# A message-passing kernel on one core: first loads over two queues, diagonals on ScalarE, memset in pieces, loads a pair ahead

## The chip, the core and the metric

The kernel runs on one core of a Trainium2 chip. The metric is device time in microseconds (us) of one execution; the time before is the median of three runs. All data is float32 or int32.

## What is computed

A graph layer on 3,125 nodes with 160 features each (64 scalars, 32 vectors of three components) and 103,125 edges sorted by their target node. Each edge has 4 attributes and 64 scalars. Per edge a small two-layer network turns the 64 scalars into 224 weights; these are multiplied with the projected features of the source node, gathered by index, and with the attributes; the messages are summed over the edges of each target. A second projection, gates and a layer norm with the residual follow. The reference, cut down:

```python
h_s = s @ lin1_ws * a * _inv(S_IN)
h_v = einsum('nci,cd->ndi', v, lin1_wv) * a[:, :, None] * _inv(V_IN)
w = silu(edge_scalars @ fc_w1 * _inv(R)) @ fc_w2 * _inv(FC_HID)
w1, w2, w3, w4, w5 = split(w, [64, 128, 160, 192], axis=-1)
es, ev = h_s[edge_src], h_v[edge_src]
m_s1 = w1 * es * e0
m_s2 = w4 * einsum('eci,ei->ec', ev, e1) * _inv(3)
m_v1 = (w2 * es)[:, :, None] * e1[:, None, :]
m_v2 = w3[:, :, None] * ev * e0[:, :, None]
m_v3 = w5[:, :, None] * cross(ev, e1[:, None, :]) * _inv(2)
agg_s, agg_v = segment_sum(mid_s, edge_dst), segment_sum(mid_v, edge_dst)
# linear maps of agg and of the node's own features, then the gates
out = layernorm(x + concat([silu(pre_s[:, :64]), sigmoid(pre_s[:, 64:]) * pre_v]))
```

## The kernel before, in words

Each engine has a program of its own (five blocks in `build`), and semaphores tie them together. Waits are written as counts. Nothing is scheduled by a planner: the order on each queue is the order in the text.

**Opening.** SyncE (`sync`, L256) issues the first loads on one queue in this order: projection weights, x parts 0 and 1 (each part is one load of `xa` and one of `xb`, `load_x`, L261), `dst_units` (L269; 116 rows, one per unit of 896 edges, with the target of each edge), x parts 2 and 3, MLP weights, `dst_tiles` (L273), output weights, attributes of the first pair. The x parts begin at node tiles 0, 4, 10 and 17 of 25 (`X_SPLIT`, L172). GpSimd (L333) fills `ones`, the zero rows of `xb`, the identity and an iota, and then zeroes all of `sums_v` in one memset of 19,200 columns (L343). TensorE (L689) warms up on `ones`, then projects the 25 node tiles to h (L702 to L718) in four PSUM banks; ScalarE scales each into SBUF (L386) and stores the h table to DRAM in three parts (L392; `TABLE_SPLIT` = 0, 11, 21, 25). VectorE (L438) scales the first weights, waits for `dst_units`, takes minimum and maximum of each unit (L462, L463), works out how many windows of 32 nodes a unit spans (L464 to L467) and lays starts and counts on two diagonals (L470, L471). Ahead of node tile 12 (`UNIT_ROWS_AFTER`, L694) TensorE multiplies the diagonals with ones (L709), which gives every partition the whole row. VectorE turns this into the loop counts (L474 to L481) and sets `s_ctl`, on which the loops of SyncE, GpSimd, ScalarE and TensorE wait. It then makes `rel`, scales the output weights and zeroes `sums_1` (L514).

**Loop.** There are 58 pairs of units, 14 tiles of 128 edges a pair; with these data each pair takes one pass. In a trip GpSimd gathers the h rows of 14 tiles by indirect DMA (L363), each when its slot is free; the first gather waits for all three table stores. TensorE runs the hidden layer for the next trip in two halves (L728), the MLP's second layer (L738), sums of messages by a selector matrix (L754) and transposes (L768, L771). VectorE makes the one-hot (L563), the selector (L576), the products (L537, L546) and adds the sums to the accumulators (L591). SyncE (L280 to L302) loads the edge scalars when a hidden half has been read, the indices when products are done, and then the attributes of the next pair.

**End.** Behind the loop SyncE loads edges once more, then x into the free rows of the accumulators (L309 to L311: `sums_1` and three times `sums_v`, 2,000 KB), and only then waits for the last products (L313) and loads the rows of x for the residual (L314, L319). TensorE waits for the accumulators and for the four x loads (L806) and computes 25 output tiles (L819); ScalarE makes the gates (L424), VectorE the residual and its statistics (L661 to L675), GpSimd and VectorE normalise (L250), SyncE stores.

Of the kernel before, what the change touches and what calls it, by code (L numbers as in the profile page):

```python
# [83 lines left out]
def build(nc, xa_d, xb_d, x_d, src_d, dst_tiles_d, dst_units_d, attr_d, edges_d, node_d, weights_d, out_d, n_nodes, n_edges):  # L84
    node_tiles = math.ceil((n_nodes + 1) / P)
    NN = node_tiles * P
    n_units = dst_units_d.shape[0]
    pairs = n_units // 2
# [14 lines left out]
    attr = sb("attr", [P, (pairs + 1) * PAIR_ATTR])  # L103
    rel = sb("rel", [P, pairs * SLOTS])
    dst_tiles = sb("dst_tiles", [P, pairs * SLOTS], I32)
    dst_units = sb("dst_units", [n_units, UNIT], I32)
# [8 lines left out]
    lo = sb("lo", [n_units, 1])  # L115
    hi = sb("hi", [n_units, 1])
    span = sb("span", [n_units, 1], I32)
    span_windows = sb("span_windows", [n_units, 1], I32)
    passes = sb("passes", [n_units, 1])
# [33 lines left out]
    eps = sb("eps", [P, 1])  # L153
    gate_sb = small[:, 0:2 * O_S].rearrange("p (s c) -> p s c", s=2)
# [38 lines left out]
    s_table = sem("table_stored")  # L193
    s_diag = sem("unit_diagonals_made")
# [41 lines left out]
    WARM_UP = 8  # L236

# [15 lines left out]
    with nc.Block() as block:  # L253

        @block.sync
        def _(sp):  # L256
# [20 lines left out]
            sp.wait_ge(s_ctl, 1)  # L277
            with sp.register("sync_iteration") as reg:
                sp.reg_mov(reg, 0)
                with sp.Fori(0, pairs) as v:  # L280
                    n = passes_of(sp, v)
                    with sp.Fori(0, n):
                        it = counted(sp, reg)
                        for half, (a, b) in enumerate(HALVES):

                            sp.wait_ge(s_hid_mm, it * 2 + (half + 1))
                            sp.dma_start(edges[:, a:b],
                                         edges_d[bass.ds(v, 1), :, a:b].rearrange("a p n -> (a p) n"))\
                              .then_inc(s_edges[half], 16)
                        for q, (a, b) in enumerate(INDEX_COLS):  # L290


                            sp.wait_ge(s_prod, it * NG + 2 * (q + 1))
                            sp.dma_start(index[q][:, :],
# [610 lines left out]
```

## Time and profile before

| what | us |
|---|---|
| median of three runs | 1131.07 (1130.45 to 1136.98) |
| the profiled execution, its own time | 1133.19 |
| its span in the trace | 1131.4 |
| busy: TensorE, VectorE, GpSimd, ScalarE | 1052.9, 843.5, 809.2, 153.1 |
| granted TensorE clock over the span | 0.979 of full speed |

Times within the trace count from the start of the span. PE is TensorE, PEld its weight load, DVE VectorE, ACT ScalarE, POOL GpSimd, SP SyncE; a trailing q marks the engine's sequencer, which issues DMAs. "idle before" is the time in which the engine stood still ahead of the instructions of a line, and the name behind the arrow is what ended it. The full clock is 2.4 GHz, half of it 1.2.

### The profile page before, as it was taken

To read this page: it belongs to the slowest core of one execution; us is meant where nothing else is said; L and a number is where in the kernel's file an instruction comes from. 1 tells how busy PE (TensorE), PEld (TensorE's weight loads), DVE (VectorE), ACT (ScalarE), POOL (GpSimd) and SP (SyncE) were. 2 spreads that over 40 slices of the span, in tenths; PEclk is the share of its full clock that TensorE was granted. 3 is DMA by queue.
4 is the path that set the end of the run, shared out by engine and by line. 5 is a ranking of instruction groups with operands and counts; after the bars stand their busy time and mean duration, and the time that the engine had idled before them with its cause. 6 is when DMAs were issued, how large, how long until landed. Compare 5 with 4: busy or idle time off the path is not lost.

```text
span 1131.4 us, 21893 instructions
## 1 busy us (share of the span) xinstructions
PE 1052.9 (93%) x4432; PEld 575.0 (51%) x4432; DVE 843.5 (75%) x2469; ACT 153.1 (14%) x296; POOL 809.2 (72%) x843
## 2 busy tenths in 40 slices
PE   6899999999999999999999999999999999999694
PEld 6454554444544545445454454544545445444394
DVE  4687777777877778787787777877777778777375
ACT  3211111110111101111111111011111101111022
POOL 6677777777777777777777777777777777777123
PEclk8899999999999999999999999999999999999797
DMA  6433333333333333334333343333433434334502
GB/s 180 109 99 100 82 101 85 98 100 83 101 86 97 99 84 99 97 86 102 83 100 101 82 101 83 100 99 84 99 85 98 101 82 101 88 95 120 128 2 71
DMA packets 109214, 107.25 MB, mean 95 GB/s; under 512 B 57334, under 2 KB 87584, under 8 KB 109044
## 3 DMA queue, kind: packets, MB, share of 16 engines
q0 software_dynamic: 38880, 66.14, 24.2%
q1 hardware_dynamic: 66932, 38.93, 13.0%
q10 hardware_dynamic: 3392, 2.06, 0.6%
q8 instruction: 4, 0.07, 0.0%
q14 instruction: 6, 0.05, 0.0%
HBM read 103.01 MB, written 4.05 MB: 95 GB/s over the span
## 4 chain that ended last, share of the span: by engine, by line
issue 34%; POOL 34%; DMA 16%; DVE 6%; PE 5%; POOLq 3%; DVEq 2%; SPq 0%; ACT 0%
POOL arena L363 33%; DMA arena<-h_table,index 13%; PE bank L819 3%; DVE arena L546 3%; DMA index<-src_dram 2%; POOLq L230 1%; PE bank L754 1%; DMA dst_units<-dst_units_dram 1%; DVE selector L576 1%; DVE arena L537 1%; POOL arena L250 1%; DVE sums_v L591 1%; POOLq L356 1%; DVEq L591 1%; POOLq L371 0%
## 5 line engine op out<-in xcount | busy, mean ns | idle before, releaser
L363 POOL DMA_INDIRECT arena<-h_table,index x812 | 772.1, 951 | 260.3 <-issue 234.3
L754 PE MATMUL bank<-arena,selector 128*128 128x416 f32 x1624 | 636.2, 526 | 48.5 <-DVE arena L546 48.5
L754 PEld LDWEIGHTS bank<-arena,selector 128*128 128x128 f32 x1624 | 290.6, 190 | 301.1 <-issue 166.1
L546 DVE TENSOR_TENSOR arena<-bank,arena 128x288 f32<-128x288 f32 x812 | 334.7, 448 | 0.0
L537 DVE TENSOR_TENSOR arena<-bank,arena 128x256 f32<-128x256 f32 x464 | 181.2, 391 | 161.3 <-DMA arena<-h_table,index 153.0
L738 PE MATMUL bank<-weights,hidden 64*128 64x224 f32 x1632 | 218.4, 380 | 0.0
L738 PEld LDWEIGHTS bank<-weights,hidden 64*128 64x128 f32 x1632 | 137.5, 187 | 149.5 <-issue 110.8
L401 ACT ACTIVATE hidden<-bank 128x512 f32<-128x512 f32 x118 | 64.2, 544 | 621.3 <-PE bank L728 621.3
L591 DVE TENSOR_TENSOR sums_v<-bank,sums_v 64x96 f32 x590 | 139.7, 252 | 6.4
L576 DVE TENSOR_TENSOR selector<-arena,attr 128x1024 f32<-128x1024 f32 x116 | 126.2, 1088 | 19.8 <-PE bank L754 17.8
L728 PE MATMUL bank<-edges,weights 128*128 128x512 f32 x236 | 116.8, 577 | 2.0 <-ACT hidden L401 2.0
L416 ACT ACTIVATE arena<-bank 128x416 f32<-128x416 f32 x116 | 60.0, 517 | 290.8 <-PE bank L754 280.8
L563 DVE TENSOR_TENSOR arena<-iota,rel 128x256 f32<-128x256 f32 x116 | 44.8, 387 | 57.2 <-issue 57.2
L728 PEld LDWEIGHTS bank<-edges,weights 128*128 128x128 f32 x236 | 36.7, 189 | 43.2 <-issue 42.9
L771 PE MATMUL bank<-ident,arena 128*96 128x128 f32 x354 | 57.9, 273 | 0.0
L250 POOL TENSOR_SCALAR arena<-arena,moments,std 128x160 f32<-128x160 f32 x19 | 17.4, 925 | 51.6 <-DVE std L681 51.6
L819 PE MATMUL bank<-weights,sums_v 96*128 96x128 f32 (+2 forms) x300 | 42.5, 294 | 0.0
L771 PEld LDWEIGHTS bank<-ident,arena 128*96 128x96 f32 x354 | 40.9, 127 | 0.0
L819 PEld LDWEIGHTS bank<-weights,sums_v 128*128 128x128 f32 (+1 forms) x300 | 40.5, 202 | 0.0
L768 PE MATMUL bank<-ident,arena 128*128 128x128 f32 x118 | 38.8, 329 | 0.4 <-DVE sums_v L591 0.3
L768 PEld LDWEIGHTS bank<-ident,arena 128*128 128x128 f32 x118 | 16.4, 139 | 33.6 <-issue 21.0
L591 DVE TENSOR_TENSOR sums<-bank,sums 64x32 f32 x118 | 20.5, 174 | 6.0 <-PE bank L771 5.9
(57 smaller groups left out, 192.5 us busy)
## 6 DMA issues: line engine op xcount, KB each, us to landing
edges<-edges_dram SPq DMA_DIRECT2D x59, 256.0 KB, 2.8
arena<-h_table,index POOLq DMA_INDIRECT x812, 2.6
edges<-edges_dram SPq DMA_DIRECT2D x59, 192.0 KB
index<-src_dram SPq DMA_DIRECT2D x174, 2.0 KB, 1.6
attr<-attr_dram SPq DMA_DIRECT2D x59, 28.0 KB
arena<-x_dram SPq DMA_DIRECT2D x1, 1120.0 KB, 5.7
index<-src_dram SPq DMA_DIRECT2D x58, 1.0 KB
h_table<-arena ACTq DMA_DIRECT2D x1, 880.0 KB, 5.1
```

The lines of the kernel that those rows point to most:

```text
L363: pool.indirect_dma_start(out=gathered[0:rows, j, :], out_offset=None, in_=table, in_offset=bass.IndirectOffsetOnAxis(ap=index[g // 2][0:r ...
L401: nc.scalar.activation(hidden[:, a:b], hidden_ps[:, 0:b - a], ACT.Silu, scale=1 / math.sqrt(HID))\
L416: nc.scalar.activation(sums_sb[:, u, :], sums_ps[u][:, 0:PROD], ACT.Copy)\
L537: nc.vector.tensor_tensor(products[:, g, 0:n, 0:2 * S_CH].rearrange("p t (a c) -> p t a c", a=2), wv[:, :, 0:2 * S_CH].rearrange("p t (a c ...
L546: last = nc.vector.tensor_tensor(products[:, g, k, 2 * S_CH:].rearrange("p (i a c) -> p i a c", i=3, a=3), kinds, ev, ALU.mult)
L576: nc.vector.tensor_tensor(selector[:, a * P:(a + n) * P].rearrange("p (j k n) -> p j k n", k=COMP, n=WINDOW), hot.rearrange("p j (k n) -> ...
L591: return nc.vector.tensor_tensor(acc, ps, acc, ALU.add)
L728: nc.tensor.matmul(hidden_ps[:, 0:b - a], w_of((0, P), C_W1, P), edges[:, a:b], start=True, stop=True)\
L738: last = nc.tensor.matmul(w_ps[(2 * q + ab) % 4][:, k * W_COLS:(k + 1) * W_COLS], hidden[r, t * P:(t + 1) * P], w_of((r.start, r.stop), C_ ...
L754: last = nc.tensor.matmul(sums_ps[ab][:, 0:PROD], selector[:, j * P:(j + 1) * P], products[:, g, k, :], start=(t == 0), stop=(t == TILES - 1))
L771: last = nc.tensor.transpose(to[0:3 * V_CH, (i + 1) * P:(i + 2) * P], sums_sb[:, u, c0:c0 + 3 * V_CH], ident[:, :])
L819: last = nc.tensor.matmul(o[:, col:col + width], sums[t], w_of((0, sums[t].shape[0]), TERM_AT[t], width), start=(t == 0), stop=(t == len(T ...
```

## The change

- **Queues.** SyncE issues: projection weights, all four x parts, MLP weights, the edge scalars and indices of the first pair, the attributes of the first pair, output weights, and the attributes of the second pair. `dst_units`, padded to 128 rows, and `dst_tiles` go to ScalarE's queue behind `node_attr`.
- **Diagonals.** ScalarE makes both ahead of its h tile 12, once VectorE has the spans. TensorE multiplies them ahead of tile 16 instead of 12. ScalarE runs one small activation first.
- **Memset.** `sums_v` is zeroed in twelve pieces, two by VectorE and ten by GpSimd; VectorE zeroes `sums_1` ahead of its wait for `dst_units`.
- **Loop loads.** A trip of SyncE's loop loads for the following pair; its number is worked out in registers. Attributes are loaded two pairs ahead. The last trip loads a row of zeros past the end. The x loads for the accumulators come behind the loop as before, but the loop's last index load now waits for the last products.

```diff
@@ SyncE
             load_weights(0)
-            load_x(0)
-            load_x(1)
-            sp.dma_start(dst_units[:, :], dst_units_d).then_inc(s_dstu, 16)
-            load_x(2)
-            load_x(3)
+            for k in range(len(X_SPLIT) - 1):
+                load_x(k)
             load_weights(1)
-            sp.dma_start(dst_tiles[:, :], dst_tiles_d).then_inc(s_dstt, 16)
+            for half in range(len(HALVES)):
+                load_edges(half, 0)
+            for q in range(len(INDEX_COLS)):
+                load_index(q, 0)
+            sp.dma_start(attr[:, 0:PAIR_ATTR], attr_d[:, 0:PAIR_ATTR]).then_inc(s_attr, 16)
             load_weights(2)
-            sp.dma_start(attr[:, 0:PAIR_ATTR], attr_d[:, 0:PAIR_ATTR]).then_inc(s_attr, 16)
-
+
+            sp.wait_ge(s_attr, 16)
+            sp.dma_start(attr[:, PAIR_ATTR:2 * PAIR_ATTR], attr_d[:, PAIR_ATTR:2 * PAIR_ATTR]).then_inc(s_attr, 16)
             sp.wait_ge(s_ctl, 1)
...
-                sp.reg_mov(reg, 0)
+                sp.reg_mov(reg, 1)
                 with sp.Fori(0, pairs) as v:
                     n = passes_of(sp, v)
-                    with sp.Fori(0, n):
-                        it = counted(sp, reg)
-                        for half, (a, b) in enumerate(HALVES):
-
+                    with sp.Fori(0, n) as j:
+                        it = sp.snap(reg, min_val=1, max_val=pairs * max_passes)
+                        sp.reg_alu(next_pair, v + (j + 1) // n, pairs, ALU.min)
+                        following = sp.snap(next_pair, min_val=0, max_val=pairs)
+                        for half in range(len(HALVES)):
                             sp.wait_ge(s_hid_mm, it * 2 + (half + 1))
...
+                            load_edges(half, following)
+                        for q in range(len(INDEX_COLS)):
                             sp.wait_ge(s_prod, it * NG + 2 * (q + 1))
...
+                            load_index(q, following)
                         sp.reg_add(reg, reg, 1)
 
-                    c = bass.ds((v + 1) * PAIR_ATTR, PAIR_ATTR)
-
-                    sp.wait_ge(s_attr, v * 16 + 16)
+                    c = bass.ds((v + 2) * PAIR_ATTR, PAIR_ATTR)
+
+                    sp.wait_ge(s_attr, v * 16 + 32)
                     sp.dma_start(attr[:, c], attr_d[:, c]).then_inc(s_attr, 16)
 
-                it = counted(sp, reg)
-                for half, (a, b) in enumerate(HALVES):
-                    sp.wait_ge(s_hid_mm, it * 2 + (half + 1))
-                    sp.dma_start(edges[:, a:b], edges_d[pairs - 1, :, a:b]).then_inc(s_edges[half], 16)
-
...
-                sp.wait_ge(s_prod, it * NG + NG)
+                sp.wait_ge(s_prod, it * NG)
...
-                sp.wait_ge(s_agg, it * NG + NG)
+                sp.wait_ge(s_agg, it * NG)
@@ GpSimd
-            pool.memset(sums_v[0:3 * V_CH, :], 0.0).then_inc(s_zeroed, 1)
+            for i in range(2, 12):
+                pool.memset(sums_v[0:3 * V_CH, i * NN // 2:(i + 1) * NN // 2], 0.0).then_inc(s_zeroed, 1)
@@ ScalarE
             act.dma_start(node_attr[:, :], node_d).then_inc(s_nodes, 16)
+            act.dma_start(dst_units[:, :], dst_units_d).then_inc(s_dstu, 16)
+            act.dma_start(dst_tiles[:, :], dst_tiles_d).then_inc(s_dstt, 16)
+            act.wait_ge(s_ones, 1)
+            nc.scalar.activation(warm[:, :], ones[:, 0:1], ACT.Copy)
             act.wait_ge(s_nodes, 16)
 
             for i in range(node_tiles):
+                if i == DIAGONALS_AT:
+                    act.wait_ge(s_const, 3)
+                    act.wait_ge(s_spans, 1)
+                    eye = ident[0:n_units, 0:n_units]
+                    nc.scalar.activation(diag[:, 0:n_units], eye, ACT.Copy, scale=lo[0:n_units, 0:1])
+                    nc.scalar.activation(diag[:, n_units:], eye, ACT.Copy, scale=passes[0:n_units, 0:1])\
+                      .then_inc(s_diag, 1)
@@ VectorE
+            nc.vector.memset(sums_1[0:S_CH, :], 0.0).then_inc(s_zeroed, 1)
+            for i in range(2):
+                nc.vector.memset(sums_v[0:3 * V_CH, i * NN // 2:(i + 1) * NN // 2], 0.0).then_inc(s_zeroed, 1)
             dve.wait_ge(s_dstu, 16)
...
-            dve.wait_ge(s_const, 3)
-            eye = ident[0:n_units, 0:n_units]
-            nc.vector.tensor_scalar(diag[:, 0:n_units], eye, lo[:, 0:1], None, ALU.mult)
-            nc.vector.tensor_scalar(diag[:, n_units:], eye, passes[:, 0:1], None, ALU.mult).then_inc(s_diag, 1)
+            dve.sem_inc(s_spans, 1)
...
-            nc.vector.memset(sums_1[0:S_CH, :], 0.0).then_inc(s_zeroed, 1)
@@ TensorE
-            UNIT_ROWS_AFTER = node_tiles // 2
+            UNIT_ROWS_AFTER = 2 * node_tiles // 3
@@ host
+    dst_u = np.full((P, UNIT), n, dst_p.dtype)
+    dst_u[:2 * pairs] = dst_p.reshape(pairs * 2, UNIT)
```

## Rows read from the trace of the kernel before

**Rows 1.** The page: its costliest group, and one line of its DMA issues.

```profile
L363 POOL DMA_INDIRECT arena<-h_table,index x812 | 772.1, 951 | 260.3 <-issue 234.3
...
edges<-edges_dram SPq DMA_DIRECT2D x59, 256.0 KB, 2.8
```

**Rows 2.** Timeline of the opening: start us, us, engine, line, operation, tiles, [idle before].

```profile
4.49 16.09 POOL L343 MEMSET sums_v<- 96x19200 f32 x1
...
15.87 0.71 PE L715 MATMUL bank<-weights,arena 128*128 128x128 f32 x2 [5.00 <-DMA arena<-xb_dram]
...
20.77 1.14 PE L709 MATMUL bank<-diag,ones 116*128 116x232 f32 x2 [2.91 <-DVE diag L471]
...
22.13 0.63 PE L717 MATMUL bank<-weights,arena 128*128 128x128 f32 x2
...
29.45 0.39 PE L717 MATMUL bank<-weights,arena 128*128 128x128 f32 x2
...
30.30 0.37 ACTq L392 DMA_DIRECT2D h_table<-arena  x1
...
33.77 1.17 POOL L363 DMA_INDIRECT arena<-h_table,index  x1 [13.20 <-DMA h_table<-arena]
```

**Rows 3.** Timeline of the last two trips and the first output matmul.

```profile
1034.92 0.95 POOL L363 DMA_INDIRECT arena<-h_table,index  x1 [0.30 <-issue]
...
1037.81 0.45 DVE L546 TENSOR_TENSOR arena<-bank,arena 128x288 f32<-128x288 f32 x1
...
1038.88 1.66 PE L754 MATMUL bank<-arena,selector 128*128 128x416 f32 x4
...
1040.76 0.57 SPq L309 DMA_DIRECT2D sums<-xa_dram  x1
...
1042.44 0.46 SPq L311 DMA_DIRECT2D sums_v<-xb_dram  x1
...
1052.11 0.84 POOL L363 DMA_INDIRECT arena<-h_table,index  x1 [0.30 <-issue]
...
1053.79 0.42 DVE L537 TENSOR_TENSOR arena<-bank,arena 128x256 f32<-128x256 f32 x1 [7.73 <-DMA arena<-h_table,index]
...
1062.13 0.45 DVE L546 TENSOR_TENSOR arena<-bank,arena 128x288 f32<-128x288 f32 x1
...
1065.86 1.67 PE L754 MATMUL bank<-arena,selector 128*128 128x416 f32 x4
...
1071.51 0.80 PE L819 MATMUL bank<-weights,sums 128*128 128x128 f32 x2 [2.64 <-DVE sums_v L591]
```

**Rows 4.** Windows: length, busy (instructions) of PE, PEld, DVE, ACT, POOL; PEclk, DMA share, GB/s.

```profile
4.96:15.87 10.91, 5.30 (x41) 4.98 (x41) 1.87 (x2) 4.89 (x11) 10.91 (x1) 1.00 0.96 248
15.87:25.97 10.10, 7.19 (x30) 6.79 (x31) 8.27 (x19) 2.36 (x6) 4.71 (x1) 0.51 0.40 127
100.00:1000.00 900.00, 863.96 (x3482) 447.29 (x3481) 693.58 (x1997) 108.70 (x205) 681.54 (x718) 1.00 0.38 93
1071.51:1076.00 4.49, 4.49 (x19) 4.49 (x20) 0.43 (x3) 0.34 (x1) 0.00 (x0) 0.50 0.08 25
```

**Rows 5.** The chain of waits in the opening: start us, us, what.

```profile
3.08 10.89 DMA dst_units<-dst_units_dram
...
16.69 3.97 DVE diag L470
```

**Rows 6.** DMA issues of the last stretch: size, median us to landing.

```profile
sums_v<-xb_dram SPq DMA_DIRECT2D x1, 400.0 KB, 13.2
```

**Rows 7.** DMA issues of the opening.

```profile
arena<-xa_dram SPq DMA_DIRECT2D x1, 448.0 KB, 5.6
```

**Rows 8.** Timeline of one trip in the middle, SyncE's queue and TensorE.

```profile
513.44 0.92 SPq L287 DMA_DIRECT2D edges<-edges_dram  x2
...
516.43 1.03 PE L728 MATMUL bank<-edges,weights 128*128 128x512 f32 x2
```

**Rows 9.** Line 286 on SyncE in the same stretch: count, min/median/max ns.

```profile
L286 SPq ALU_OP  x1: 37/37/37, 513.8 to 513.8; - x1
```

More of the change, by code:

```diff
@@ L113, in build @@
     sums_v = sb("sums_v", [P, 6 * NN])
[L115 to L119, printed above, removed]
+    lo = sb("lo", [P, 1])
+    hi = sb("hi", [P, 1])
+    span = sb("span", [P, 1], I32)
+    span_windows = sb("span_windows", [P, 1], I32)
+    passes = sb("passes", [P, 1])
     diag = sb("diag", [n_units, 2 * n_units])
@@ L264, in load_x, with load_edges @@
                 sp.dma_start(xb[3 * V_CH:P, a:b], xb_d[:, a:b]).then_inc(s_x[k], 16)
-            load_weights(0)
-            load_x(0)
-            load_x(1)
-            sp.dma_start(dst_units[:, :], dst_units_d).then_inc(s_dstu, 16)
-            load_x(2)
-            load_x(3)
-            load_weights(1)
-            sp.dma_start(dst_tiles[:, :], dst_tiles_d).then_inc(s_dstt, 16)
+            def load_edges(half, pair):
+                a, b = HALVES[half]
+                sp.dma_start(edges[:, a:b], edges_d[bass.ds(pair, 1), :, a:b].rearrange("a p n -> (a p) n"))\
+                  .then_inc(s_edges[half], 16)
@@ new lines, in load_index @@
+            def load_index(q, pair):
+                a, b = INDEX_COLS[q]
+                sp.dma_start(index[q][:, :], src_d[bass.ds(pair, 1), :, a:b].rearrange("a p n -> (a p) n"))\
+                  .then_inc(s_index[q], 16)
+            load_weights(0)
+            for k in range(len(X_SPLIT) - 1):
+                load_x(k)
+            load_weights(1)
+            for half in range(len(HALVES)):
+                load_edges(half, 0)
+            for q in range(len(INDEX_COLS)):
+                load_index(q, 0)
@@ L274, in _ @@
+            sp.dma_start(attr[:, 0:PAIR_ATTR], attr_d[:, 0:PAIR_ATTR]).then_inc(s_attr, 16)
             load_weights(2)
[L275 removed]
+            sp.wait_ge(s_attr, 16)
+            sp.dma_start(attr[:, PAIR_ATTR:2 * PAIR_ATTR], attr_d[:, PAIR_ATTR:2 * PAIR_ATTR]).then_inc(s_attr, 16)
             sp.wait_ge(s_ctl, 1)
[L278 to L279 removed]
+            with sp.register("sync_iteration") as reg, sp.register("following_pair") as next_pair:
+                sp.reg_mov(reg, 1)
@@ L286, in _ @@
                             sp.wait_ge(s_hid_mm, it * 2 + (half + 1))
[L287 to L290, printed above, removed]
+                            load_edges(half, following)
+                        for q in range(len(INDEX_COLS)):
                             sp.wait_ge(s_prod, it * NG + 2 * (q + 1))
-                            sp.dma_start(index[q][:, :],
-                                         src_d[bass.ds(v, 1), :, a:b].rearrange("a p n -> (a p) n"))\
-                              .then_inc(s_index[q], 16)
+                            load_index(q, following)
@@ L894 @@
         place(4 + i, 2 * V_CH, OUT_V[CROSS[5 - 2 * i][3]], l2v[S_CH + V_CH:])
-    arrays = {"xa": xa, "xb": xb, "x": x, "src": src_t, "dst_tiles": dst_t,
-              "dst_units": dst_p.reshape(pairs * 2, UNIT), "attr": attr_t, "edges": edges, "node": node, "weights": w}
+    arrays = {"xa": xa, "xb": xb, "x": x, "src": np.concatenate([src_t, np.zeros((1,) + src_t.shape[1:], src_t.dtype)]), "dst_tiles": dst_t,
+              "dst_units": dst_u, "attr": attr_t, "edges": edges, "node": node, "weights": w}
     nc = bacc.Bacc("TRN2", target_bir_lowering=False, num_devices=1)
```

18 lines of the change are left out of this document (12 added, 6 removed).

## The prediction

> **What bounds the kernel now.** I read the page's groups first: GpSimd's 812 gathers take 0.95 us each, with 0.30 us of issue ahead of almost all of them [rows 1]. That is 812 x 1.2555 = 1019 us, and the timeline agrees: the first starts at 33.77 and the last at 1052.11, so they run without a break [rows 2, 3]. TensorE shows more busy time, but in the stretch 100 to 1000 it is busy 864 of 900 us [rows 4], which leaves 36 us over 51 trips, 0.7 us of slack a trip; the vector engine follows the gathers. So the 58 trips are a block of fixed length that starts when the first gather does. What can move is the stretch ahead of 33.77 and the stretch behind the last gather.
>
> The opening is read by the timeline. The first gather was released by the last store of the h table, issued at 30.30 [rows 2]. The store waits for the 25 h tiles, and these stood still twice: TensorE waited 5.0 us for the third part of x until 15.87, then 2.9 us for the diagonals until 20.77 [rows 2]. The chain of waits names the other half: dst_units took 10.89 us from its issue at 3.08, and the first diagonal took 3.97 us on VectorE [rows 5], a 116x116 operation that ended together with GpSimd's 16.09 us memset (from 4.49 to 20.58) [rows 2]. After each pause TensorE ran at the lower clock: 0.51 of full speed as a mean from 15.87 to 25.97, against 1.00 before [rows 4].
>
> The closing is read by the timeline of the last trip. At 1040.76 SyncE begins to issue four loads of x into the accumulators, 2,000 KB, and the last of them, issued at 1042.44, lands 13.2 us later, at 1055.6 [rows 3, 6]. The gathers of that trip share the DMA engines with them: VectorE waits 7.73 us for one [rows 3]. The last product then ends at about 1062.6, and the output matmuls begin at 1071.51 [rows 3].
>
> **The change part by part. 1, order and queues of the first loads.** dst_units and dst_tiles leave SyncE's queue for ScalarE's, at about 1.2 and 1.6 us. They are 460 and 416 KB (the first padded to 128 rows), and the x parts with the first weights are 2.18 MB. The DMA engines moved 248 GB/s in the stretch 4.96 to 15.87 [rows 4]; I count with 240 from 1.75 us on and split it evenly between the two queues while both have work. Part 0 of x is then complete at about 5.8 us (TensorE is warmed up until 4.8 by matmuls on ones, so this costs it a us at most), part 1 at 9.6, part 2 (1.52 + 0.88 = 2.40 MB) at 1.75 + 10.0 = 11.8, call it 12.0, part 3 at 14.7. dst_units lands between 6.8 (as the 448 KB part of x, 5.6 us [rows 7]) and 12.1 (its own 10.89 us [rows 5]); I take 7.5, near the row of x, since both have 128 rows now.
>
> The row shows 10.89 us for 406 KB, and 5.6 us for 448 KB issued just behind it [rows 5, 7]. The Trainium skill (DMA: Bandwidth & Descriptors, Why a DMA increments its semaphore by 16 and not by 1) says that a transfer is spread over the largest number of engines up to 16 that divides its slowest dimension: 116 rows go over 4 engines, 128 over 16. By that rule the padding alone mends this load; by the row of its own duration it would come at 12.1.
>
> **2, memsets and diagonals.** VectorE now zeroes sums_1 (3,200 columns) and two of twelve pieces of sums_v (1,600 each) before it waits for dst_units: 6,400 columns, at GpSimd's rate of 19,200 in 16.09 us [rows 2] 5.4 us, from about 4.3, when the weights are scaled, to 9.7. If its memsets and GpSimd's pieces exclude each other, 12.4. Then come the two reductions and three small steps, which lay between the landing of dst_units and the first diagonal before, 13.97 to 16.69 [rows 5]: unit spans at 12.4 (15.1 at worst). ScalarE makes the two diagonals at its tile 12, some 0.4 us each (its copy of the last h tile and the way to the store fill 0.46 us, 29.84 to 30.30 [rows 2]), so at about 14.8. TensorE now wants them at tile 16. The 3.97 us are gone, but what is late next is the x load: tiles 10 to 15 start at 12.0 and take 6 x 0.45 = 2.7 at the high clock and 6 x 0.86 = 5.2 at the low one (an h tile is two lines of 0.39 or 0.63 us each that overlap [rows 2]; tiles began 0.45 or 0.86 apart), so tile 16 is reached between 14.7 and 17.2; I take 16.3. The unit matmul adds 0.6 to 1.15, the nine tiles left 4.0 (high) to 7.7 (low); I take 0.8 and 4.6, near the high row, since it was back at 0.39 by the last tiles in the profile too [rows 2]. The h tiles end at 21.7 (29.5 before), ScalarE's copy at 22.6, and the first gather follows the store's issue by 3.5 us as before [rows 2]: 26.1. More is in flight now, since edges and indices were moved ahead of the loop: I add 0.4. First gather at 26.5, between 24.5 and 29. ScalarE's first table load is moved ahead of the h tiles; it lay under TensorE's wait for x part 2 already, so I count nothing, and a us if ScalarE were to gate the h tiles. GpSimd's ten pieces end at 18 (23.3 if excluded by VectorE), loop counts at about 20, VectorE's weight scaling and one-hot at about 27, before the first product at 31: all covered. **Gain of the opening: 33.8 - 26.5 = 7.3 us (4.8 to 9.3).**
>
> **3, the loop.** Loads for the following pair are issued on the same counts as before (the register starts at 1, so each wait is the old one), and the attributes too. New are register steps on SyncE between the attribute load and the edges: j+1, a quotient, a sum, a minimum, a bound check. What is queued behind them is the edges load, and TensorE waits for that. In a trip in the middle the edges are issued at 513.44 and land 2.8 us later [rows 1, 8], at 516.24, and TensorE takes them at 516.43: 0.2 us of slack. One SyncE register step takes 0.037 us [rows 9], and I put as much again for the gap: five cost 0.4 us. TensorE's hidden layer comes 0.2 us late in each trip, inside its 0.7 us of slack. I count 0. If the quotient is dear, every us above 0.9 costs 57 us (a rival below).
>
> **4, the end.** The old code issued the x loads as soon as hidden layers of the last trip allowed, ahead of the wait for the last products. Now the last index load, which waits for the last product, stands ahead of them on SyncE's queue, so they no longer meet the gathers. Without them the last trip goes as the one before: there the gather at 1034.92 was followed by the end of the last product at 1038.26 and of TensorE's last sum at 1040.54 [rows 3]. From the gather at 1052.11: last product 1055.5, last sum 1057.7, and with the 4.0 us from last sum to output matmul (1067.53 to 1071.51 [rows 3]) ready at 1061.7. But the x loads now take the wait's place. Their first issue came 2.5 us after the product's end, 1040.76 against 1038.26 [rows 3], with index, attribute and two edges loads between; without the edges (two issues in 0.92 us, gaps included [rows 8]) it is 1.6: 1057.1. From first issue to last landing it took 14.9 us before [rows 3, 6]. That is the dear end: 1072.0. By bytes (2,000 KB of x of 3,300 with edges and eleven gathers, some 1.6 us for the start, as an estimate) it is 9.7: 1066.8. I take 11.0, nearer the sum by bytes, as nothing shares the engines now, but not at it, since the sharing was not complete over the whole 14.9 us: 1068.1. The first residual rows, 1,120 KB, queue behind and land some 5 us later, when VectorE has the first output tile (it came 4.1 us after the first matmul); a us of delay there is absorbed, since TensorE starts at the low clock as before (0.50 [rows 4]) and VectorE catches up. **Gain of the end: 1071.5 - 1068.1 = 3.4 us (-0.5 to 4.7).**
>
> Sum: 7.3 + 3.4 = 10.7 us on a span of 1131.4, so 1120.7; the profiled execution was 1133.19, 2.1 above the median of the runs. From the median: 1131.07 - 10.7 = **1120.4 us**, -0.95%. A change below 1% (11.3 us) is about what a measurement of this kernel cannot tell from none.
>
> **The rivals.** *The opening is bound by bytes* (0.17). All that is queued early, 4.2 MB of loads with the edges and 2.0 MB of table stores, would at 240 GB/s be through at 27.6, and the last store at 29. Against it: loads and stores use two queues, and the last store is small, 320 KB of the 2,000, and followed by the first gather in 3.5 us [rows 2]. Then the opening gives 4.8 and the time is 1131.07 - 8.2 = 1122.9. *The clock stays high and x comes fast* (0.18): h tiles end at 19.6, first gather 24.5, x at the end lands at 1066.8: 9.3 + 4.7 = 14.0 us, 1117.1. *The x loads at the end take as long as they did* (0.10): the end gives -0.5 and the time is 1131.07 - 6.8 = 1124.3. *The change does not do what it says* (0.05): the exclusion of the memsets persists between VectorE's conversions and GpSimd's pieces, and dst_units still takes its 10.9 us behind two queues; then TensorE waits at tile 16 until 20, the opening gives 3.5, and it is 1124.2. *Slower* (0.05): the quotient on SyncE. From 0.9 us of added steps on, the hidden layer's wait exceeds TensorE's slack, and the loop grows by 57 times the rest; at 1.3 us added that is +22.8 against -10.7: 1143. For it speaks only that no row shows such a step; against it that the steps seen are short and even.
>
> The Trainium skill (SBUF — State Buffer, Who interferes with whom) says that a VectorE operation in a 2-port mode and any GpSimd operation exclude each other for a whole instruction, and that one with at most one SBUF input outside those modes doesn't. The 3.97 us of the diagonal [rows 5] bear it out; by it the memsets on the two engines would run side by side, spans at 12.4.
>
> **How the numbers follow.** The forecast has 0.45. Range: 1115.5 to 1126, which takes in the bounds of both parts but for the corner where all goes well or all badly, and leaves out the slower case. Faster by over 1% means below 1119.8: the fast rival and a good third of the forecast's own width, with some of the others: 0.42. Slower by over 1%: 0.05. Within 1%: 0.53.
>
> **What would show it.** In the new profile: dst_units landed by 8 us; TensorE's pause for x part 2 ends near 12; no diagonal on VectorE, two on ScalarE near 14 to 15; the h tiles end near 21.7; first gather near 26.5 and last one 1018.3 us later; no vector wait above 1.5 us for a gather in the last trip; TensorE's output matmuls released by the x loads, 12 to 13 us after the last product. Wrong it is if gathers lose their even step of 1.2555 us, if TensorE waits for edges in each trip, or if the first gather waits for the loop counts.

## The result, and the profile after

| | us |
|---|---|
| kernel before, median of 8 runs | 1132.68 (1130.45 to 1136.98) |
| changed kernel, median of 8 runs | 1124.99 (1123.32 to 1127.23) |
| ratio | 0.9933, 95% interval 0.9915 to 0.995 |
| profiled execution of the changed kernel, its own time and span | 1123.32, 1121.5 |

The change gains 7.7 us where 10.7 were forecast. The block of gathers that sets the time is still there, in the page's group and line of DMA issues (against [rows 1]):

```profile
L372 POOL DMA_INDIRECT arena<-h_table,index x812 | 774.4, 954 | 253.6 <-issue 239.6
...
edges<-edges_dram SPq DMA_DIRECT2D x59, 256.0 KB, 2.7
```

The opening of the changed kernel, in the timeline (start us, us, engine, line, operation, tiles, [idle before]), answers to [rows 2]:

```profile
1.22 0.45 ACTq L391 DMA_DIRECT2D dst_units<-dst_units_dram  x1
...
4.50 13.79 POOL L352 MEMSET sums_v<- 96x1600 f32 x10
4.94 2.73 DVE L481 MEMSET sums<- 64x3200 f32 x1 [0.72 <-issue]
7.94 1.39 DVE L483 MEMSET sums_v<- 96x1600 f32 x1 [0.28 <-issue]
9.62 1.39 DVE L483 MEMSET sums_v<- 96x1600 f32 x1 [0.28 <-issue]
11.04 1.09 DVE L485 TENSOR_REDUCE lo<-dst_units 128x1 f32<-128x896 int32 x1
...
14.69 0.56 PE L728 MATMUL bank<-diag,ones 116*128 116x232 f32 x2
...
16.22 2.14 DVE L498 CAST base_i<-unit_rows 128x116 int32<-128x116 f32 x1
...
18.88 0.39 PE L736 MATMUL bank<-weights,arena 128*128 128x128 f32 x2
...
19.73 0.37 ACTq L412 DMA_DIRECT2D h_table<-arena  x1
...
24.62 1.17 POOL L372 DMA_INDIRECT arena<-h_table,index  x1 [6.33 <-DMA h_table<-arena]
```

Neither pause of 5.0 or 2.9 us is left, and the last h tile still runs at 0.39 us a line. The first gather starts at 24.62 where it started at 33.77. The windows of the same stretches as in [rows 4] (busy us and instructions of PE, PEld, DVE, ACT, POOL; PEclk, DMA share, GB/s) say why: the granted clock stays at 1.00, and the DMA engines move 310 GB/s where they moved 248.

```profile
4.96:15.87 10.91, 8.66 (x74) 8.48 (x74) 8.57 (x10) 6.57 (x19) 10.91 (x9) 1.00 1.05 310
15.87:25.97 10.10, 7.45 (x55) 5.58 (x53) 9.02 (x24) 5.54 (x12) 3.58 (x3) 1.00 0.85 250
100.00:1000.00 900.00, 870.61 (x3479) 445.36 (x3476) 695.38 (x1993) 108.52 (x205) 682.15 (x715) 1.00 0.38 93
1062.69:1067.19 4.50, 4.50 (x22) 4.50 (x23) 0.47 (x3) 0.34 (x1) 0.00 (x0) 0.57 1.16 314
```

The closing, against [rows 3]. The last gather no longer meets the x loads, and in exchange TensorE stands still 10.64 us for them:

```profile
1045.41 0.84 POOL L372 DMA_INDIRECT arena<-h_table,index  x1 [0.30 <-issue]
...
1050.06 0.57 SPq L317 DMA_DIRECT2D sums<-xa_dram  x1
...
1053.41 1.23 DVE L610 TENSOR_TENSOR sums_v<-bank,sums_v 64x96 f32 x5
...
1062.69 0.76 PE L838 MATMUL bank<-weights,sums 128*128 128x128 f32 x2 [10.64 <-DMA sums_v<-xb_dram]
```

The chain of waits has the same load as one piece of the path, from its issue to its landing:

```profile
1051.75 10.81 DMA sums_v<-xb_dram
```

Both kernels were profiled a second time later, and the two pairs together are the best account of where the time went. The four stretches add up to the spans; times are us.

| stretch | before | after | gain | before, 2nd | after, 2nd | gain |
|---|---|---|---|---|---|---|
| to the first gather | 33.77 | 24.62 | 9.15 | 33.40 | 24.29 | 9.11 |
| first to last gather | 1018.34 | 1020.79 | -2.45 | 1018.46 | 1018.80 | -0.34 |
| last gather to output matmul | 19.40 | 17.28 | 2.12 | 18.81 | 17.06 | 1.75 |
| output matmul to the end | 59.89 | 58.81 | 1.08 | 57.03 | 59.95 | -2.92 |
| span | 1131.4 | 1121.5 | 9.9 | 1127.7 | 1120.1 | 7.6 |

The opening gives 9.1 both times, 1.8 more than forecast. What is off lies behind it, in three places. As the mean of the two pairs, the x loads at the end give 1.5 less than forecast, the block of gathers 1.4 less and the output stage, at another clock, 0.9 less. That makes 8.75; the medians say 7.7, and this last 1 us is not seen in the two pairs.

One caution for all that follows: four more profiles have the changed kernel's code up to the first gather or nearly so (e1, e8, e9, e11), and with the two of the table it starts at 24.29 to 26.20. A difference of the opening of less than 2 us between two single profiles shows nothing.

### The profile page after: what moved, and what is told of

Read it like the earlier page. It is cut to its first block, busy times and chain, and to the rows that moved or that the text cites. A ratio compares the mean times of both kernels' runs of the same rounds, so it can differ in the third digit from the quotient of the medians.

```text
span 1121.5 us, 21968 instructions
## 1 busy us (share of the span) xinstructions
PE 1053.1 (94%) x4432; PEld 567.8 (51%) x4432; DVE 847.7 (76%) x2469; ACT 153.8 (14%) x299; POOL 809.3 (72%) x852
## 3 DMA queue, kind: packets, MB, share of 16 engines
q10 hardware_dynamic: 3680, 2.94, 0.8%
## 4 chain that ended last, share of the span: by engine, by line
POOL 42%; issue 36%; DMA 9%; PE 4%; POOLq 4%; DVE 3%; DVEq 1%; SPq 0%; ACT 0%
POOL arena L372 41%; DMA arena<-h_table,index 7%; PE bank L838 3%; POOLq L233 2%; DVE arena L565 2%; DMA sums_v<-xb_dram 1%; DMA index<-src_dram 1%; POOL arena L254 1%; PE bank L773 1%; POOLq L365 1%; POOLq L380 1%; DMA arena<-xb_dram 1%; DVE arena L556 0%; POOLq L357 0%; PE bank L734 0%
## 5 line engine op out<-in xcount | busy, mean ns | idle before, releaser
L747 PE MATMUL bank<-edges,weights 128*128 128x512 f32 x236 | 120.5, 593 | 3.4 <-ACT hidden L421 2.0
L610 DVE TENSOR_TENSOR sums<-bank,sums 64x32 f32 x118 | 20.5, 174 | 3.3 <-PE bank L790 3.2
## 6 DMA issues: line engine op xcount, KB each, us to landing
arena<-x_dram SPq DMA_DIRECT2D x1, 1120.0 KB, 13.7
```

The lines of the kernel that those rows point to most:

```text
L610: return nc.vector.tensor_tensor(acc, ps, acc, ALU.add)
L747: nc.tensor.matmul(hidden_ps[:, 0:b - a], w_of((0, P), C_W1, P), edges[:, a:b], start=True, stop=True)\
```

## The experiments

Ratios are to the kernel before, run on the same chip alongside; its median differed from one set of runs to the next (1130.1 to 1134.4 us), so ratios are compared, not medians.

### The end: x loads earlier

```diff
@@ SyncE, behind the loop: the four x loads removed
@@ ScalarE, behind the first hidden layer
             silu(0, 1, True)
+            act.wait_ge(s_table, 3 * 16)
+            act.dma_start(sums_1[S_CH:P, :], xa_d[0:S_CH, :]).then_inc(s_xsum, 16)
+            for i, v_i in enumerate((xa_d[S_CH:S_CH + V_CH, :], xa_d[S_CH + V_CH:P, :], xb_d)):
+                act.dma_start(sums_v[3 * V_CH:P, 2 * i * NN:(2 * i + 1) * NN], v_i).then_inc(s_xsum, 16)
```

> The changed kernel with the four x loads of the accumulators issued on ScalarE's queue right behind the last store of the h table instead of behind the loop. Theory (the end is gated by these loads): the output matmuls start 1 to 2 us after the last addition to the accumulators, as TensorE then waits for nothing else, so 7 to 8 us come off the changed kernel's time (some 1117 us); VectorE waits once for a gather in the first trip, up to 8 us, and GpSimd's gathers keep their even step, since GpSimd runs about ten gathers ahead. Rival 1 (what slows gathers costs wherever it lies): the wait in the first trip is never made up, because TensorE has only 0.7 us of slack a trip, and the time stays within 2 us of the changed kernel. Rival 2 (the residual's rows gate the end too): only 3 to 4 us come off, and the first output tile's VectorE work waits for the rows of x.

Measured: 1117.46 us, ratio 0.9859 (0.9837 to 0.9882). The first gather is where it was, 24.50. The timeline of the end has the output matmul 9.35 us behind the last gather, in place of 17.28, and released by the last sums, no more by x:

```profile
1047.74 0.84 POOL L368 DMA_INDIRECT arena<-h_table,index  x1 [0.30 <-issue]
...
1057.09 0.49 PE L838 MATMUL bank<-weights,sums 128*128 128x128 f32 x2 [2.64 <-DVE sums_v L610]
```

The 0.49 is the second part of the gain: the stage begins at the high clock. From here to the end it takes 57.0 us, as in the two other profiles that begin so (the second of before and the best kernel below, 57.0 each), against 58.5 to 60.0 in the eleven that begin with 0.76 to 0.80 for this instruction. All ten profiles in which TensorE stood 8.7 to 11.9 us for x are among the eleven. The eleventh is the first of before, with a pause of 2.64 us, as long as in the three that begin high; so such a pause is seen with either clock, and the long one with the low clock alone. It costs its own length and 1.5 to 3 us behind it.

The early loads are not free. In the first trip the vector engine waits 11.63 us for a gather, where up to 8 had been expected:

```profile
37.48 0.42 DVE L556 TENSOR_TENSOR arena<-bank,arena 128x256 f32<-128x256 f32 x1 [11.63 <-DMA arena<-h_table,index]
```

GpSimd then waits once, 0.77 us, and the first 30 steps of the gathers take 39.8 us in place of 37.8. The rest of the wait is made up, so the first rival is off. The next thing late is the residual's x, for which the vector engine waits 2.94 us at 1059.97, with the output tiles queued behind it; TensorE doesn't stop for that.

### The end alone, in the kernel before

```diff
@@ the kernel before, SyncE behind the loop
-                sp.dma_start(sums_1[S_CH:P, :], xa_d[0:S_CH, :]).then_inc(s_xsum, 16)
...
                 sp.wait_ge(s_prod, it * NG + NG)
+                sp.dma_start(sums_1[S_CH:P, :], xa_d[0:S_CH, :]).then_inc(s_xsum, 16)
...
```

> The kernel before with one edit: its four x loads stand behind the wait for the last products. Theory: the gathers of the last trip are undisturbed, the last product ends some 3.3 us after the last gather's start, the x loads land 12 to 13 us after their first issue as in the changed kernel, and the time falls by 2 to 3 us. Rival (my sum's 11.0 us for these loads holds where less else is queued): 3.5 to 4 us. Rival 2 (the disturbed gathers cost nothing in the end): 0 or a few us slower.

Measured: 1131.5 us, ratio 0.9979 (0.9967 to 0.9991). The move by itself gains some 2.4 us: last gather to output matmul 15.3 us in place of 19.40. Of these 4.1 us the block of gathers, 1021.8 us here, takes 3.4 back in the profile; why it does is open (below). The loads take 12.4 us from first issue to the matmul here too:

```profile
1057.54 0.57 SPq L310 DMA_DIRECT2D sums<-xa_dram  x1
...
1069.95 0.77 PE L818 MATMUL bank<-weights,sums 128*128 128x128 f32 x2 [8.74 <-DMA sums_v<-xb_dram]
```

That it gains 2 us more than the whole change does in this stretch (15.3 against 17.28) is the queue ahead of the loads: here they are issued 2.9 us behind the last gather, in the changed kernel 4.65, since the last trip's index and attribute loads stand ahead of them.

### The opening: rows of dst_units

```diff
-            act.dma_start(dst_units[:, :], dst_units_d).then_inc(s_dstu, 16)
+            act.dma_start(dst_units[0:n_units, :], dst_units_d[0:n_units, :]).then_inc(s_dstu, 16)
@@ VectorE's reductions and span steps on n_units rows too
```

> The changed kernel with dst_units loaded as 116 rows instead of 128, still on ScalarE's queue. Theory (116 rows go over few engines and clog them for what is queued beside): dst_units lands 9 to 11 us after issue instead of 5.2, parts of x that are queued beside it land some us later too, and the first gather starts 1 to 4 us later than 24.6. Rival (the queue alone made the difference): it lands after 5 to 6 us and the first gather stays within 0.5 us of 24.6.

Measured: 1128.47 us, ratio 0.9949 (0.9932 to 0.9965); first gather at 31.09, 6.5 us later, which is more than the theory allowed (1 to 4). With 116 rows, on ScalarE's queue, the load is waited for until 13.92:

```profile
13.92 1.08 DVE L485 TENSOR_REDUCE lo<-dst_units 116x1 f32<-116x896 int32 x1 [2.91 <-DMA dst_units<-dst_units_dram]
```

So it takes 12.7 us where the padded one, 10% larger, takes 5.2. It holds up its neighbours as well. The DMA issues of the opening, first the changed kernel's (size, median us from issue to landing), then this one's:

```profile
dst_units<-dst_units_dram ACTq DMA_DIRECT2D x1, 448.0 KB, 5.2
...
dst_tiles<-dst_tiles_dram ACTq DMA_DIRECT2D x1, 406.0 KB, 5.7
...
arena<-xb_dram SPq DMA_DIRECT2D x1, 112.0 KB, 7.3
```

```profile
dst_tiles<-dst_tiles_dram ACTq DMA_DIRECT2D x1, 406.0 KB, 14.6
...
arena<-xb_dram SPq DMA_DIRECT2D x1, 112.0 KB, 13.2
```

It is by these neighbours that the first gather is late. TensorE waits 4.95 us for the first part of x, and its tiles then run at the low clock, 0.63 us a line in place of 0.39:

```profile
9.52 0.77 PE L734 MATMUL bank<-weights,arena 128*128 128x128 f32 x2 [4.95 <-DMA arena<-xb_dram]
```

The spans are ready at 16.6, and ScalarE comes to the diagonals only at 20.5. So 6.5 of the opening's 9.1 us are lost without the padding, and the second queue alone does not mend it. (That is no share of the 9.1: the next section takes away something else, with the padding in place, and loses 7.8.) The padded load on SyncE's old queue was not run, so what the second queue brings is not known. The Trainium skill's rule on rows and engines (DMA: Bandwidth & Descriptors, Why a DMA increments its semaphore by 16 and not by 1: 4 engines for 116 rows, 16 for 128) agrees with 12.7 against 5.2 us.

### The opening: memset and diagonals, two by two

Diagonals on the vector engine, memset in pieces (e4); diagonals on ScalarE, one memset (e5); both undone (e6):

```diff
@@ e4, e6: VectorE, behind the passes
+            dve.wait_ge(s_const, 3)
+            nc.vector.tensor_scalar(diag[:, 0:n_units], eye, lo[0:n_units, 0:1], None, ALU.mult)
+            nc.vector.tensor_scalar(diag[:, n_units:], eye, passes[0:n_units, 0:1], None, ALU.mult).then_inc(s_diag, 1)
@@ e5, e6: GpSimd
-            for i in range(2, 12):
-                pool.memset(sums_v[0:3 * V_CH, i * NN // 2:(i + 1) * NN // 2], 0.0).then_inc(s_zeroed, 1)
+            pool.memset(sums_v[0:3 * V_CH, :], 0.0).then_inc(s_zeroed, 1)
@@ e5, e6: VectorE's pieces removed, sums_1 zeroed behind the output weights
```

> The changed kernel with only the diagonals back on VectorE; the memset stays in pieces. Theory (a VectorE operation of this kind waits for the GpSimd memset that runs, and gets in at a piece's end): each diagonal waits at most one or two pieces of 1.4 us, both are done by 17 us, and the first gather starts 1 to 3 us later than 24.6. Rival (VectorE must wait until GpSimd has no memset left, at 18.3): the diagonals end at 18.4 and the first gather starts 4 us later or more.

> The changed kernel with one 16 us memset on GpSimd and none on VectorE ahead of dst_units; the diagonals stay on ScalarE. Theory (only VectorE operations meet the memset, and the diagonals no longer do): the spans are ready at 9 to 10 instead of 13.7, the diagonals are where they were, VectorE's conversions of the unit rows wait until 20.6, the loop counts come at 21, still ahead of the last table store, and the first gather starts within 0.5 us of 24.6; the time is the changed kernel's. Rival (the loop counts become late, since VectorE's weight scaling and its other work stand behind them): the first product comes more than 1 us later than 4.6 us after the first gather.

> The changed kernel with the diagonals on VectorE and one 16 us memset on GpSimd, both as before; queues and loop stay as changed. Theory (once the loads are early, the diagonals behind the memset are what is late next): the first diagonal ends at 20.6 to 20.7, TensorE waits for it at its tile 16 from 14.7 on and goes on at the lower clock, and the first gather starts 7 to 9 us later than 24.6, which is all of the opening's gain. Rival (the loads were the opening's gain): the first gather starts at most 3 us later.

| first gather at, us; time, us (ratio) | memset in pieces | one memset |
|---|---|---|
| diagonals on ScalarE | 24.62; 1124.99 (0.9933) | 24.32; 1124.77 (0.9952, 0.9935 to 0.9969) |
| diagonals on VectorE | 28.78; 1127.48, one run | 32.44; 1133.18 (0.9988, 0.9976 to 1.0001) |

ScalarE's diagonals are worth 4.2 us of opening with pieces and 8.1 without; the pieces are worth 3.7 us only where the diagonals are on the vector engine, and nothing that the time shows in the kernel as changed. With one memset (e5) the zeroing of `sums_1` stands behind the first gather, and the first product comes 7.8 us behind that gather in place of 4.6, as the rival had it; the first 30 steps of the gathers take 39.0 us in place of 37.8, too little to be seen in the time.

The timelines show the exclusion. In e4 (where the rival came true) the diagonals are held from 13.72 until GpSimd's last piece ends at 18.28, and in e6 from 9.15 until its one memset ends. A conversion of the same 116 columns takes 0.22 us in e6 when no memset runs beside it.

```profile
13.72 4.63 DVE L486 TENSOR_SCALAR diag<-ident,lo 116x116 f32<-116x116 f32 x1
...
14.11 4.17 POOL L352 MEMSET sums_v<- 96x1600 f32 x3
```

```profile
9.15 11.51 DVE L482 TENSOR_SCALAR diag<-ident,lo 116x116 f32<-116x116 f32 x1
```

Pieces back to back let the vector engine in no earlier than one memset does; only that they end sooner (two of twelve went to VectorE) helped. In the changed kernel the conversion at L498 is held in the same way, 16.22 to 18.36, but the last table store is issued later than that and hides it. VectorE's own memsets, beside GpSimd's, ran in 2.73 and 1.39 us, 0.85 to 0.87 ns a column where GpSimd's pieces took 0.86, so those don't exclude each other.

### The loop: the quotient, and slower steps on SyncE

```diff
@@ e8
-                        sp.reg_alu(next_pair, v + (j + 1) // n, pairs, ALU.min)
+                        sp.reg_alu(next_pair, v + 1, pairs, ALU.min)
@@ e9: three, e11: two
                         following = sp.snap(next_pair, min_val=0, max_val=pairs)
+                        for _ in range(3):
+                            passes_of(sp, v)
```

> The changed kernel with the number of the following pair taken as v+1, which leaves out the quotient for pairs of several passes (there is none in these data). Theory (SyncE's added step delays the hidden layer by 0.2 us a trip inside TensorE's slack): the gap between attribute load and edges load falls from 1.85 to 1.6 us, TensorE's hidden layer comes 1.50 us behind its sums again, and the time stays that of the changed kernel within 2 us. Rival (the added step is why the changed kernel gained 7.7 us and not the 12 of its opening and end): 3 us or more come off.

Measured: 1123.59 us, ratio 0.9935 (0.9912 to 0.9959), so the quotient can't be told from none. From the attribute load to the edges load it is 1.85 us in the changed kernel, 1.74 without the quotient (1.6 had been expected) and 1.60 before, as medians over the trips. TensorE's hidden layer comes 0.12 us later in the changed kernel than before and without the quotient.

> The changed kernel with three more reads of the pass count on SyncE in each trip, ahead of the edges load: some 1.5 us more. Theory (my rule: above 0.9 us of added steps each us costs 57): the gap attribute to edges is 3.3 us, TensorE waits for edges some 1.7 us in each trip, 1.0 more than its slack, and the time is 45 to 60 us above the changed kernel's. Rival (the slack is larger, as VectorE waits for gathers 2.5 us a trip): 0 to 15 us above.

> The changed kernel with two more readings of the pass count on SyncE per trip, between the attribute load and the edges load (the computed output stays the same). Three of them lengthened the step from one load to the other by 1.69 us (0.56 us each) and the block of gathers by 27 us. The prediction's rule, slack for 0.9 us of added steps in all: here 0.24 + 1.13 = 1.37 us are added, so 0.47 x 57 = 27 us more, about 1152. The rule with the threshold as the run with three shows it (1.93 us added, 27 us, so that the slack is 1.93 - 27/57 = 1.45 us): nothing more, 1123 to 1126, with TensorE waiting for the edges about 1.0 us a trip and still not late for the gathers. A third, that the loss grows in proportion to the added steps without a threshold (27 / 1.69 x 1.13): 18 us more, about 1143.

Measured: 1151.87 and 1149.28 us, one run each; first to last gather 1047.62 and 1045.29 us. The step between the two loads grew by 1.69 and 1.14 us. The forecast's rule (free up to 0.9 us, then 57 us for each us) said 59 and 27; what came is 28 and 25 over the changed kernel's two profiles (mean 1019.8), so neither this rule nor the two alternatives that I had set beside it for two reads (nothing, or 18 us in proportion) holds; for two reads alone the first comes near. Two reads cost nearly as much as three. The waits of TensorE over 100:1000 with two reads (line, what it waited for: us, times, longest), then those of GpSimd, show that TensorE stands still for the edges, 1.0 us a trip and more than the 0.7 us that the prediction gave it as slack, but that nobody downstream does:

```profile
PE bank L749 <- DMA edges<-edges_dram: 51.6, 50, 1.2
PE bank L775 <- DVE arena L567: 6.5, 26, 0.4
```

```profile
POOL arena L374 <- issue: 188.6, 619, 0.3
POOL arena L374 <- DVE arena L567: 24.1, 79, 0.3
```

GpSimd never waits longer than the 0.3 us that lies ahead of every gather. It is the gathers themselves that are longer. The timeline of one trip with two reads:

```profile
506.28 0.96 DVE L597 TENSOR_TENSOR selector<-arena,attr 128x768 f32<-128x768 f32 x1
506.65 1.41 POOL L374 DMA_INDIRECT arena<-h_table,index  x1 [0.30 <-issue]
```

and of one in the changed kernel, once with a gather that starts inside the selector operation, once with it ahead:

```profile
486.68 0.94 POOL L372 DMA_INDIRECT arena<-h_table,index  x1 [0.30 <-issue]
486.81 1.23 DVE L595 TENSOR_TENSOR selector<-arena,attr 128x1024 f32<-128x1024 f32 x1 [0.33 <-PE bank L773]
...
493.91 0.96 DVE L595 TENSOR_TENSOR selector<-arena,attr 128x768 f32<-128x768 f32 x1
494.25 1.44 POOL L372 DMA_INDIRECT arena<-h_table,index  x1 [0.30 <-issue]
```

Over whole timelines: a gather that starts inside the selector operation (two inputs from SBUF), over 0.14 us ahead of its end, ends 0.81 to 0.84 us behind that end, however long it had been under way. One that starts later than that takes its usual 0.94 to 0.97, and so does one that starts ahead of the operation or within its first 0.03 us. (Only the very first gather, longer by 0.22 us in any case, ends up to 1.05 behind.) So it seems to go on only when the operation is over. Of gathers that start inside it, at least 0.25 us ahead of its end, 8 are lengthened in the profile before, 11 in that after, 8 in the best kernel below, and 57 and 54, one a trip, with two and three reads.

That is the whole loss. Call the even step the mean from one gather to the next where the first starts outside selector and one-hot operations (both have two inputs from SBUF). The gathers that start inside took 31.4 and 33.7 us more than the even step with two and three reads, against 5.1 and 3.3 in the changed kernel's two profiles; that is 27.2 and 29.5 more. The even step was shorter, which gives back some 2. Together 25 and 28, as measured. SyncE's delay moved TensorE, and with it the selector, onto the start of a gather. The Trainium skill (SBUF — State Buffer, Who interferes with whom) says that a VectorE instruction with two SBUF inputs contends with a GpSimd instruction that reads SBUF; these rows agree, and 0.1 to 0.7 us is what one such start costs in those profiles, 0.5 with the reads added. That the index list is what the gather reads is my reading and was not tested apart, and no run moved the selector by other means than SyncE's delay.

### Both kernels once more

> The kernel before, unchanged, for a second profile. From first to last gather the first profile of it has 1018.34 us, where six later profiles (of the changed kernel and of edits of it) have 1019.3 to 1023.2. Theory (the length of the block of gathers differs from one execution to the next whatever the code, because the share of gathers lengthened beside the vector engine's two-input operations and the ordinary step of 1.248 to 1.254 us differ): this profile has another length than the first, 1019.5 to 1022.5. Rival (the change made the loop longer, by its register steps on SyncE): it is 1018.3 within 0.4 us again.

> The changed kernel, unchanged, for a second profile. From first to last gather its first profile has 1020.79 us. Theory (the length differs between executions of the same code): it differs from 1020.79 by 0.5 us or more, anywhere from 1018.5 to 1023. Rival (the length belongs to the code): 1020.8 within 0.4 us. The opening should be within 1.6 us of 24.6 at the first gather (the kernel without the quotient, whose opening is the same code, had 26.2).

Measured: 1018.46 and 1018.80 us from first to last gather; the times are 1129.47 and 1121.90. Before repeats its length to 0.12 us, against my theory for it; after does not repeat, 2.0 us less, against the rival for it. The part that varies is the lengthened gathers: started in selector and one-hot operations, they took 4.8 us more than the even step in both profiles of before, 5.1 and 3.3 in those of after, and 6.7 in that with the x loads early. The other part is the even step itself: 1.2495 and 1.2496 in the two of before, 1.2521 and 1.2519 in those of after, which is 2 us over 812 gathers. It has two levels, 1.2494 to 1.2497 and 1.2517 to 1.2526, and a build keeps to one, but the level follows none of the changed parts: with the loop as before and x moved it is 1.2526, with the changed loop and one memset 1.2497, with 116 rows 1.2495. Nor does it follow the chip: on each of the three that the experiments ran on both are found. Its cause stays open.

### What the runs point to

The x loads early, one memset, and no quotient (which is right here, as each pair takes one pass; with more passes it would load the wrong pair):

> The changed kernel with the x loads on ScalarE's queue behind the last table store, one memset of sums_v on GpSimd (the first sums' memset on the vector engine behind the weights) and, on SyncE, the next pair by one addition in place of the quotient. The x loads alone gave 1117.5 (ratio to the kernel before 0.986). If memset pieces and quotient bring nothing, as the runs with each alone say (1124.8 and 1123.6 against 1125.0), this is the same within 0.15%: 1116 to 1119, first gather 24.3 to 26.2, output stage starting without a wait for x. Rival (each is worth the 0.5 to 1.4 us that its median showed): 1115 to 1116.

Measured: 1114.29 us median of 5 (1112.11 to 1115.02), ratio 0.984 (0.9825 to 0.9855): 17 us below the kernel before alongside (1131.65), and below what either theory had. Against the x loads alone (0.9859) the intervals overlap, so the further edits are not shown to bring anything; in the profiles, the block of gathers is 4.0 us shorter (1019.26) and the first gather 1.0 us later (25.53). The last gather to the output matmul is 9.2 us:

```profile
1044.79 0.84 POOL L367 DMA_INDIRECT arena<-h_table,index  x1 [0.30 <-issue]
...
1054.01 0.49 PE L835 MATMUL bank<-weights,sums 128*128 128x128 f32 x2 [2.64 <-DVE sums_v L607]
```

## Why the prediction was right or wrong

- **Level.** The forecast of 1120.4 is 4.6 us low. 1.6 of it is the base (1131.07 of three runs; eight gave 1132.68), 3.0 the gain. The gain is as near as that by some luck: the opening gave 1.8 more than its term, where end, block and output stage gave 3.8 less. It is below 1% (0.67%), yet the interval of the ratio, 0.9915 to 0.995, tells it from none, which the prediction doubted.
- **What bounds it: mostly right.** The time is opening, block of gathers, closing. But the block is not "of fixed length": it was 1018.3 to 1023.2 us in the profiles without added reads, and the changed kernel's two had 2.45 and 0.34 us more than before's. That term was put at 0. Nor is 1.2555 us an even step: it is the mean of an even 1.2495 and of lengthened ones.
- **Opening: mechanisms right, size too small.** 7.3 forecast, 9.1 measured, as in the opening half of the rival in which the clock stays high and x comes fast (first gather at 24.5; it was 24.6); its other half, x fast at the end, did not come. dst_units landed at 6.4 (7.5 forecast). VectorE's memsets took 5.5 us (5.4) but started at 4.94 and not 4.3, with gaps of 0.3 between them, so the spans came at 13.7 (12.4). The diagonals came at 13.84 all the same (14.8), since ScalarE had got to tile 12 by then. The term that was sized wrong is the x load at 240 GB/s: there is no wait for parts 2 and 3, 310 GB/s moved, and tile 16 came at 14.7 (16.3). The h tiles ended at 19.3 (21.7), and 1.0 us of this was given back, as the gather followed the last store by 4.9 us and not 3.9.
- **Loop: right that the steps on SyncE are free** (0.25 us against the 0.4 counted, TensorE's hidden layer 0.12 us late where 0.2 was said, no quotient to be seen in the time). Wrong in the rule behind the slower rival: not a slack of 0.7 us but whether a gather's start falls into the selector operation decides. With 1.14 and 1.69 us of delay the block grew by 0.44 and 0.48 us a trip, not by 0.47 and 1.02; longer delays were not run.
- **End: too large.** 3.4 forecast, 2.1 and 1.75 measured. The first issue came 1.6 us behind the last product's end, as worked out; the loads took 12.5 us to their landing where 11.0 was taken out of 9.7 to 14.9, so TensorE was released 14.2 us behind the last product and not 12 to 13. The DMA engines moved 193 GB/s over these 12.5 us, some of it rows of the residual, and never the 310 of the opening, though they were busy for 0.92 of the time; before they had moved 201 GB/s over the 14.9 us from the first issue to the last landing. The sum by bytes, 9.7 us, would need more than that. Why the rate is lower here is open. The sums alone would have let the output start 9.4 us behind the last gather, as e1 shows (9.6 forecast). What the sum lacks is the clock: "TensorE starts at the low clock as before" took the one profile for a rule. Before starts that stage at either level, the changed kernel, with its pause of 10.4 and 10.6 us, at the low one in each of its profiles and in those of its edits that leave the x loads where they are. In the second pair of profiles this costs 2.9 us; in the first, where both begin low, the stage is 1.1 us shorter.

## What to carry to other kernels

A load that is moved out of the way of others can become what its consumer waits for: ask when the consumer could start without it, and put it where a delay is made up, here right behind the opening's stores, 1,000 us ahead, where it cost the gathers 2 us and not TensorE 10. On an engine that runs at even pace beside another, a delay matters less by its length than by what it comes to lie on: look at the durations of the bound engine's own instructions, not only at its waits. And where a fix has two halves (move the blocked operation, shorten the blocker), run them two by two: here one of them was worth nothing once the other was in.

## What was unexpected of the hardware

- A gather that starts while a vector operation with two SBUF inputs runs (but for the first 0.03 us of it) ends no earlier than 0.81 us behind it, up to 1.69 us long in place of 0.95; an operation that starts behind the gather's start costs it nothing.
- A load of 116 rows slows the loads beside it, on the other queue too: 112 KB of x took 13.2 us and not 7.3.
- GpSimd's pieces of a memset, back to back, held a small vector operation (116 columns) over three of them (4.63 us).
- The even step of the gathers differs by 2 to 3 ns between builds of nearly the same kernel, and is the same within 0.2 ns in two profiles of one.
